# Attention: a step's value products as one group of four matmuls over 512 query columns, in the step's second half

**Trace summary.** One profiled execution on the slowest core, in us unless ns is written; L12 is line 12 of the kernel. 1 busy time (PEld: TensorE's weight loads), 2 busy tenths in 40 slices (PEclk: granted clock), 3 DMA queues, 4 the chain that ended last, 5 costly groups with the idle time before them and its releaser, 6 DMA issues. The chain is left out here.

```text
span 1030.9 us, 17430 instructions
## 1 busy us (share of the span) xinstructions
PE 866.9 (84%) x6510; PEld 697.0 (68%) x6510; DVE 629.0 (61%) x1540; ACT 443.8 (43%) x971; POOL 243.1 (24%) x319
## 2 busy tenths in 40 slices
PE   3589869878989978999965888988897698899995
PEld 2344434534544467999954777888897698889995
DVE  2558867766777456545468576666666543654555
ACT  1236846755667724424314253353353232343331
POOL 1202631571398102513201000000000000233230
PEclk9769999989989999999967899999999899999998
DMA  8700370292078335258152000000000000943715
GB/s 255 239 1 1 132 260 1 76 341 102 2 275 300 156 134 212 73 185 302 50 192 114 1 2 1 1 0 0 0 1 1 1 2 1 394 158 129 269 60 175
DMA packets 46493, 118.49 MB, mean 115 GB/s; under 512 B 5892, under 2 KB 28572, under 8 KB 42064
## 3 DMA queue, kind: packets, MB, share of 16 engines
q1 hardware_dynamic: 43344, 109.44, 29.6%
q0 software_dynamic: 3072, 8.03, 2.2%
HBM read 69.96 MB, written 47.87 MB: 114 GB/s over the span
## 5 line engine op out<-in xcount | busy, mean ns | idle before, releaser
L696 DVE TENSOR_REDUCE attn_nm<-banks 128x2 f32<-128x1024 f32 x128 | 155.2, 1219 | 51.5 <-PE banks L884 51.3
L540 ACT ACTIVATE attn_pt<-banks 128x512 f32<-128x512 f32 x256 | 139.7, 598 | 42.6 <-PE banks L904 39.8
L904 PE MATMUL banks<-attn_qp,attn_kp 64*128 64x512 f32 x256 | 105.4, 475 | 13.5 <-ACT attn_qp L522 11.0
L884 PE MATMUL banks<-attn_kp,attn_qp 64*128 64x512 f32 x256 | 93.4, 486 | 9.3 <-DVE attn_nm L696 5.6
L1204 ACT ACTIVATE moe_sil<-banks 128x256 f32<-128x256 f32 (+1 forms) x96 | 36.6, 382 | 131.5 <-PE banks L67 130.8
L65 PE MATMUL banks<-ssm_ft_hi,ssm_w_hi 128*128 128x256 f32 x256 | 77.0, 301 | 17.7 <-DVE ssm_work L1896 17.4
L919 PE MATMUL banks<-attn_pt,attn_v 128*32 128x256 f32 x1024 | 82.9, 399 | 1.9 <-ACT attn_ot L529 1.8
L904 PEld LDWEIGHTS banks<-attn_qp,attn_kp 64*128 64x128 f32 x256 | 43.8, 192 | 54.8 <-ACT attn_pt L540 25.6
L1214 DVE TENSOR_TENSOR moe_hid<-moe_sil,banks 128x256 f32<-128x256 f32 (+1 forms) x96 | 40.0, 418 | 62.1 <-ACT moe_sil L1204 61.4
L1985 POOL TENSOR_TENSOR ssm_rq<-ssm_ms,proj_nhalf 128x4 f32<-128x4 f32 x8 | 11.7, 1459 | 268.7 <-DVE ssm_ms L2266 268.7
L66 PE MATMUL banks<-ssm_ft_lo,ssm_w_hi 128*128 128x256 f32 x256 | 73.4, 287 | 0.0
(11 more groups left out here) (332 smaller groups left out, 2558.6 us busy)
## 6 DMA issues: line engine op xcount, KB each, us to landing
moe_expert_hi<-split_experts SPq DMA_DIRECT2D x14, 704.0 KB, 6.9
moe_expert_lo<-split_experts SPq DMA_DIRECT2D x14, 704.0 KB, 8.3
attn_raw<-in_wexp SPq DMA_DIRECT2D x18, 544.0 KB, 4.7
split_experts<-split_first_hi SPq DMA_DIRECT2D x5, 1088.0 KB, 6.8
split_experts<-split_first_lo SPq DMA_DIRECT2D x5, 1088.0 KB, 8.9
moe_expert_hi<-split_experts SPq DMA_DIRECT2D x14, 384.0 KB, 8.1
moe_expert_lo<-split_experts SPq DMA_DIRECT2D x14, 384.0 KB, 9.4
split_experts<-split_second_hi SPq DMA_DIRECT2D x4, 1088.0 KB, 6.9
```

What stands on the lines that cost most here:

```text
L540: act.activation(pt[:, T % 3, a, :], ps_sc[:, a % 2, :], ACT.Exp, scale=HD ** -0.5).then_inc(exp_done, 1)
L696: dve.tensor_reduce(nm[:, qt, 2 * i:2 * i + 2], ps_ring[:, ring.slot(name), :, :], AX_X, ALU.max, negate=True).then_inc(emptied["dve"], 1)
L884: ins = pe.matmul(o[:, half, :], qp[rows, i, at:at + P], kp[rows, i // 2, :], start=True, stop=True)
L904: pe.matmul(ps_sc[:, a % 2, :], kp[rows, g, P * kt:P * (kt + 1)], qp[rows, 2 * g + a // 2, :], start=True, stop=True).then_inc(sc_filled, 1)
```

**Starting point.**

| | us |
|---|---|
| median of 3 runs | 1035.41 |
| lowest and highest | 1033.59, 1035.71 |
| the profiled execution, its own time | 1032.71 |
| span of its profile | 1030.9 |
| TensorE busy in the span | 866.9 (84%) |
| VectorE busy | 629.0 (61%) |
| ScalarE busy | 443.8 (43%) |
| GpSimd busy | 243.1 (24%) |

**Task.**

```python
q = (x @ wq).reshape(bs, S, N_HEADS, HEAD_DIM)        # S = 512, 16 heads of 16
k = (x @ wk).reshape(bs, S, N_KV_HEADS, HEAD_DIM)     # 8 key heads, each for two query heads
v = (x @ wv).reshape(bs, S, N_KV_HEADS, HEAD_DIM)
...
scores = jnp.einsum('bhsd,bhtd->bhst', q, k_e) * inv_sqrt_d
...
probs = jax.nn.softmax(scores.astype(jnp.float32), axis=-1).astype(scores.dtype)
out = jnp.einsum('bhst,bhtd->bhsd', probs, v_e)
out = jnp.transpose(out, (0, 2, 1, 3)).reshape(bs, S, N_HEADS * HEAD_DIM)
return out @ wo
```

**Patch.**

`weighted_values` loses its argument `half`. It makes four matmuls of 512 query columns in place of two groups of four with 256, and is called once in a step, where the second half was called: behind the fourth score product. The waits that stood before the first half move with it.

```diff
-                def weighted_values(T, half):
+                def weighted_values(T):
                     b, s = divmod(T, STEPS)
                     g, kt = s // TB, s % TB
-                    if half == 0:
-                        if s == 0:
-                            pe.wait_ge(v_copied, TB * (b + 1))
-                            pe.wait_ge(ones_set, 2)
-                        if kt == 0 and T > 0:
-                            pe.wait_ge(ot_copied, T // TB)
-                        pe.wait_ge(exp_done, 4 * T + 4)
-                    qs = slice(S // 2 * half, S // 2 * (half + 1))
+                    if s == 0:
+                        pe.wait_ge(v_copied, TB * (b + 1))
+                        pe.wait_ge(ones_set, 2)
+                    if kt == 0 and T > 0:
+                        pe.wait_ge(ot_copied, T // TB)
+                    pe.wait_ge(exp_done, 4 * T + 4)
                     for a in range(4):
-                        ins = pe.matmul(ps_pv[32 * a:32 * a + 32, qs], v[:, b % 2, kt, 2 * g + a // 2, :],
-                                        pt[:, T % 3, 2 * (a % 2) + a // 2, qs],
-                                        start=(kt == 0 and half == 0), stop=(kt == 3 and half == 1))
-                    if half == 1:
-                        ins.then_inc(pv_done, 1)
+                        ins = pe.matmul(ps_pv[32 * a:32 * a + 32, :], v[:, b % 2, kt, 2 * g + a // 2, :],
+                                        pt[:, T % 3, 2 * (a % 2) + a // 2, :], start=kt == 0, stop=kt == 3)
+                    ins.then_inc(pv_done, 1)
...
                         score(T, 1)
-                    if 2 <= T < LONG + 2:
-                        weighted_values(T - 2, 0)
                     if s == 0 and 0 < b < B:
                         pack(b, "k1")
...
                         score(T, 3)
                     if 2 <= T < LONG + 2:
-                        weighted_values(T - 2, 1)
+                        weighted_values(T - 2)
```

**Outcome.** Run time went up by 1.1%.

| | before | after |
|---|---|---|
| median, us | 1033.59 (5 runs) | 1043.89 (5 runs) |
| lowest and highest, us | 1027.86, 1035.71 | 1041.35, 1046.07 |
| the profiled execution, us, and its span | 1032.71, 1030.9 | 1043.12, 1041.3 |
| PE busy in the span, us | 866.9 | 860.8 |

The ratio of after to before is 1.0107, with a 95% interval of 1.0070 to 1.0145: the kernel became 1.1% slower, some 10 us, although TensorE's busy time fell by 6 us.

What follows compares the result with a forecast made beforehand. TensorE was taken to set the attention's pace, but only just. Losses of 9 and 4 us against a 3 us gain made about 10 us at worst, cut to 4 us for VectorE waits: 1039 us, range 1029 to 1048.

Steps and rivals of the forecast that it cites:

- A step without other work in its first half ends 0.43 us later: Attention steps whose first half holds only value products: TensorE idles there, the 1.0 us group follows; about a third lose 0.43 us.
- The group of 512 columns holds TensorE for 1.0 us, 0.14 us less than two halves: Value products: a half holds TensorE 0.57 us, the second 256 columns about 0.43 us; 64 steps save 9 us.
- Steps with transposes or a projection in their first half gain up to 0.14 us: Attention steps that keep their filler gain up to 0.14 us; about a third of 64 steps, 3 us.
- Later waits on VectorE swallow part of the delay, so 4 us of some 10: Attention: of a net loss of about 10 us at worst, later VectorE waits swallow part, leaving 4 us.
- The sum of 10 us: Over 64 steps: a third lose 0.43 us (9 us), a third half that (4 us), a third gain 0.14 us (3 us).
- TensorE sets the pace: Attention, 40 to 340 us: TensorE only just sets the pace; score products waited 2.3 us for exponentials, value products 1.8 us.

**Why the prediction had the direction and missed the size.**

The forecast was 1039 us, a loss of some 4 us; 1043.9 us came, a loss of some 10 us. It lies within the stated range of 1029 to 1048 us because that was wide enough for a gain as well. The main cause: the change puts 0.43 us more in front of what follows a step's fourth score product, and the 0.57 us that it takes out of the first half mostly stood in a wait. With the first half of the value products left out in 48 of 64 steps, and the second as it was, the kernel took 1033.4 us, 0.9996 times the time before (0.9965 to 1.0027). With the change undone in 15 steps alone, the ratio fell from 1.0107 to 1.0018 (0.9995 to 1.0041), and the intervals right behind the groups that were short again gave back 4.9 us of the attention's 10.9 us. An interval runs from the start of one step's last value group to the start of the next step's.

- **A step without other work in its first half ends 0.43 us later: right.** One such step of the last sequence took 3.25 us from its first score product to the next step's before and 3.67 us after; the third score product waits for the first one's exponential and starts 1.18 us after the first without value products in between, 1.23 us with them.
- **The group of 512 columns holds TensorE for 1.0 us, 0.14 us less than two halves: right in size, wrong in reason.** It was put down to columns that follow in the same matmuls. Two groups of 256 columns placed back to back took the same 1.00 us, and the kernel with that move alone, the two groups behind the fourth score product and still 256 wide, was slower too, 1.0060 times the time before (1.0032 to 1.0088). The page Perfetto Trace Analysis of the Trainium skill, section Matmuls, says that larger matmuls are more efficient than smaller ones; between twice 256 and once 512 columns these traces show no gain (1.07 and 1.06 us busy).
- **Steps with transposes or a projection in their first half gain up to 0.14 us: wrong for the most part.** Only four of the 46 intervals that end in the steps 1 to 12 are shorter by 0.14 us or more, and no step is so in every sequence. It was taken for granted that such work keeps TensorE busy. It waits too: transposes, projections and requeries (transposes for a later group of heads) share one bank of PSUM, `ps_m`, and each use of it must be copied out by ScalarE and VectorE before the next. Here are two such rows and the copies between them, before the change (timeline of the second sequence; the transposes of one step, then the projection in the next step's first half):

```profile
165.46 0.64 PE L919 MATMUL banks<-attn_pt,attn_v 128*32 128x256 f32 x8
166.03 0.66 PE L836 MATMUL banks<-all_ident,attn_ao 128*128 128x128 f32 x4
...
166.72 0.60 ACT L533 ACTIVATE attn_at_hi<-banks 128x512 fp32r<-128x512 f32 x1 [0.51 <-PE banks L836]
...
167.28 0.64 PE L919 MATMUL banks<-attn_pt,attn_v 128*32 128x256 f32 x8
167.35 0.69 DVE L723 TENSOR_TENSOR attn_at_lo<-banks,attn_at_hi 128x512 fp32r<-128x512 f32 x1 [0.77 <-ACT attn_at_hi L533]
...
168.10 0.50 PE L65 MATMUL banks<-attn_wqkv_hi,attn_xt_hi 128*128 128x512 f32 x1 [0.18 <-DVE attn_at_lo L723]
```

  and the same place after:

```profile
169.59 1.06 PE L917 MATMUL banks<-attn_pt,attn_v 128*32 128x512 f32 x8
170.59 0.66 PE L836 MATMUL banks<-all_ident,attn_ao 128*128 128x128 f32 x4
...
171.28 0.60 ACT L533 ACTIVATE attn_at_hi<-banks 128x512 fp32r<-128x512 f32 x1 [0.99 <-PE banks L836]
...
171.91 0.69 DVE L723 TENSOR_TENSOR attn_at_lo<-banks,attn_at_hi 128x512 fp32r<-128x512 f32 x1 [1.24 <-ACT attn_at_hi L533]
...
172.65 0.50 PE L65 MATMUL banks<-attn_wqkv_hi,attn_xt_hi 128*128 128x512 f32 x1 [0.75 <-DVE attn_at_lo L723]
```

  From the transposes to the projection it is 2.07 us before (166.03 to 168.10) and 2.06 us after (170.59 to 172.65). Before, half of the value products lies inside that chain, at 167.28, and TensorE is idle for 0.18 us; after, it is idle for 0.75 us. What moved the projection is the group ahead of the transposes: 0.57 us from its start to theirs before, 1.00 us after. Idle work with zero weights, put back into the first half of 15 steps that have such transposes or projections, left the time at 1044.8 us beside the changed kernel's 1043.9: of 8.6 us put in, 2.0 us came out in the intervals. They did in the steps 8 and 12 alone; in step 12 the prediction was right that the filler keeps TensorE busy (0.39 us each time), and there the interval became only 0.03 to 0.04 us longer in the first three sequences.
- **Later waits on VectorE swallow part of the delay, so 4 us of some 10: the mechanism exists, the size is wrong.** It is seen in some steps: behind step 9's group in the second sequence TensorE's wait for VectorE fell from 1.08 to 0.66 us, and the interval stayed at 5.3 us. But 19 of the 46 intervals of the steps 1 to 12 are longer by 0.41 to 0.43 us, which makes 8.1 of the attention's 10.9 us, and there nothing was swallowed. The sum of 10 us had already counted a third of the steps as losing half and a third as gaining; the cut from 10 to 4 us had no figure behind it. This is the term that was sized wrong. That 10 us is about what came is in part chance, as the count behind it is not what the intervals show: 19 of 46 lose all of the 0.43 us, 19 change by at most 0.12 us.
- **TensorE sets the pace: wrong,** and the root of the two points above. It was busy for 254 of the 291 us between 75 and 366 us, and yet 27 us less work left the time as it was. In the 31 intervals of the steps 1 to 12 that had less work and ran at full clock in both executions, 17.7 us of work went and 1.8 us of time. The score products' waits for exponentials were few (2.3 us from 40 to 340 us) because the value products of the first half, which hung on no late result, had been filling them. The prediction looked at the waits of the score and value products alone; before the change the transposes already waited 14.9 us in that stretch, 9.7 us of it for VectorE. The page Perfetto Trace Analysis of the Trainium skill, section Identifying the Most-Contended Engine, says that the matmul busy share is no good measure of how close TensorE is to its roofline. No run here measured a roofline, but the share misled here too: 87% busy, and next to nothing gained by less work.

The part that stays open: the steps 13 to 0 of each sequence took 74.5 us in all before, 75.9 us after and 73.5 us with the move alone, each in one profiled execution. In each of the three the granted clock was at 0.50, the level of 1.2 GHz, for 17.1 us between the first and the last group, all of it within these steps but in different places. Before, the steps 13 to 0 from the first to the second sequence ran at full clock and took 20.4 us; with 6.8 us at 0.50 after, they took 23.0 us. But the three sums differ at the same 17.1 us, so the clock is not all of it, and what else decides there stays open. So does whether the move alone (1.0060) is really less than the change (1.0107); their 95% intervals overlap.

**What to carry to other kernels.**

Work that needs nothing recent is worth most in the place where its engine waits anyway; to see what a place is worth, take the work away there, or put idle work in, and time that, since an engine that is 87% busy without waits may be filled rather than pressed. Behind a step's last score, ask what stands next in the queue and starts a chain (here the transposes whose copies free a shared bank): 0.43 us ahead of it came back in full in 19 of 46 intervals, and vanished where a longer wait for another engine stood behind it. Putting two short groups together saved 0.14 us of TensorE's time by their being neighbours, and the kernel became slower all the same.

**What the runs showed of the hardware that was not expected.**

Four products of 32 output rows with 256 columns, twice in a row, take as long as once with 512 columns (1.07 and 1.06 us). And with the first halves left out, the granted clock was at 0.50 for longer than before: 30.7 us beside 17.1 us from the first to the last value group. One stretch of it (window, us, then busy us by engine; the clock is the third number from the right):

```profile
76.00:80.00 4.00, 2.75 (x19) 1.14 (x17) 3.93 (x8) 2.14 (x5) 0.42 (x2) 1.00 0.00 0
80.00:84.00 4.00, 3.43 (x17) 1.50 (x16) 2.95 (x4) 2.54 (x6) 1.58 (x4) 0.58 0.00 0
84.00:88.00 4.00, 3.25 (x16) 1.41 (x16) 2.02 (x2) 2.72 (x6) 0.00 (x0) 0.50 0.01 2
```

The 0.50 is the level of 1.2 GHz; in the 4 us ahead of the fall PE was busy for 2.75 us. In the kernel before, the clock was 1.00 from 80 to 88 us. The three intervals there, of the steps 3 to 5 of the first sequence, were longer by 0.3, 1.5 and 1.1 us than before, some 3 us, which may hide as much of what leaving the work out gave in that execution. Over the whole program the mean granted clock was 0.928 with the halves left out (median of ten executions) and 0.935 before (19 executions). Why it fell more is not shown.
